# First cross attention with all scores ahead and a mask by difference of exponentials, weights rounded by DVE, norms of element 0 moved up

**Trace summary.** One profiled execution on the slowest core, in us unless ns is written; L12 is line 12 of the kernel. 1 busy time (PEld: TensorE's weight loads), 2 busy tenths in 40 slices (PEclk: granted clock), 3 DMA queues, 4 the chain that ended last, 5 costly groups with the idle time before them and its releaser, 6 DMA issues.

```text
span 1887.9 us, 38209 instructions
## 1 busy us (share of the span) xinstructions
PE 1610.5 (85%) x15417; PEld 870.3 (46%) x15417; DVE 1245.8 (66%) x2208; ACT 893.0 (47%) x1563; POOL 597.2 (32%) x545
## 2 busy tenths in 40 slices
PE   7785355699999999777589899999999999999997
PEld 2543232456655656323154545545455454454543
DVE  5575546666656666332686787867878678786783
ACT  2433122244444443333255565655656556566563
POOL 3355000000000000000174464644646446464461
PEclk8998566799999999777689999999999999999998
DMA  5130001000000000000322132230421413224130
GB/s 208 37 121 1 0 1 37 3 7 19 2 19 20 1 20 2 1 1 1 130 76 105 58 124 74 93 123 22 154 82 53 131 58 110 88 80 131 35 99 12
DMA packets 49517, 110.50 MB, mean 59 GB/s; under 512 B 15168, under 2 KB 20032, under 8 KB 48192
## 3 DMA queue, kind: packets, MB, share of 16 engines
q1 hardware_dynamic: 49344, 108.07, 17.5%
HBM read 28.61 MB, written 0.52 MB: 15 GB/s over the span
## 4 chain that ended last, share of the span: by engine, by line
PE 58%; DVE 18%; POOL 10%; issue 6%; ACT 6%; DMA 1%; DVEq 0%; SPq 0%; POOLq 0%; ACTq 0%
POOL big L593 6%; PE ps L380 6%; PE ps L255 5%; PE ps L266 4%; PE ps L271 4%; PE ps L370 3%; POOL big L578 3%; PE ps L1290 3%; PE ps L1341 3%; PE ps L291 2%; PE ps L1350 2%; PE ps L353 2%; PE ps L1309 2%; PE ps L1683 2%; DVE big L1534 2%
## 5 line engine op out<-in xcount | busy, mean ns | idle before, releaser
L585 POOL TENSOR_TENSOR big<-big 128x512 f32<-128x512 f32 x112 | 146.5, 1308 | 1054.2 <-DMA big<-big 1053.6
L593 POOL TENSOR_TENSOR big<-big,nm 128x384 f32<-128x384 f32 x224 | 182.5, 836 | 171.2 <-DVE nm L565 171.2
L353 PE MATMUL ps<-ident,big 128*128 128x128 f32 x896 | 146.7, 292 | 50.5 <-POOL big L593 38.4
L507 DVE TENSOR_TENSOR big<-ps,big 128x512 f32<-128x512 f32 x224 | 154.1, 688 | 45.3 <-POOL big L586 15.4
L478 ACT ACTIVATE big<-big 128x384 f32<-128x384 f32 x224 | 110.8, 525 | 151.4 <-DVE big L552 151.4
L508 DVE TENSOR_TENSOR big<-ps,big 128x512 f32<-128x512 f32 x224 | 152.7, 682 | 0.0
L586 POOL TENSOR_TENSOR big<-big 128x512 f32<-128x512 f32 x112 | 145.0, 1295 | 0.0
L353 PEld LDWEIGHTS ps<-ident,big 128*128 128x128 f32 x896 | 99.7, 145 | 97.9 <-POOL big L593 89.4
L485 ACT ACTIVATE big<-ps 128x512 f32<-128x512 f32 x224 | 121.8, 587 | 48.4 <-PE ps L353 45.9
L1534 DVE TENSOR_TENSOR big<-ps,fix 128x512 f32<-128x512 f32 x192 | 119.2, 684 | 36.7 <-PE ps L1290 36.3
L549 DVE TENSOR_REDUCE nm<-ps 128x4 f32<-128x384 f32 x224 | 114.2, 552 | 36.8 <-PE ps L339 33.9
(11 more groups left out here) (276 smaller groups left out, 2891.4 us busy)
## 6 DMA issues: line engine op xcount, KB each, us to landing
big<-big SPq DMA_DIRECT2D x224, 256.0 KB, 2.4
big<-big SPq DMA_DIRECT2D x112, 128.0 KB, 2.4
big<-in_F_w SPq DMA_DIRECT2D x6, 1536.0 KB, 8.0
big<-big SPq DMA_DIRECT2D x84, 64.0 KB, 2.0
big<-in_D_w SPq DMA_DIRECT2D x12, 256.0 KB, 3.0
big<-in_F_wo SPq DMA_DIRECT2D x6, 512.0 KB, 3.3
big<-in_F_w SPq DMA_DIRECT2D x6, 341.0 KB, 3.0
big<-in_A_w SPq DMA_DIRECT2D x1, 1536.0 KB, 9.4
```

Source lines behind the costliest of these rows:

```text
L353: last = pe.transpose(ps[:, 4 + h, 128 * j:128 * j + 128], P[:, 2 * (p % 2) + h, at0:at0 + 128], ident[:, :])
L507: dve.tensor_tensor(tmp[:, i, w, :], ps[:, k, :], tb[:, 2 * w, :], ALU.mult).then_inc(*part.mark((key, b, p, 0)))
L585: pool.tensor_tensor(Q[:, p, :], tmp[:, i, 0, :], swp[:, i, 0:T], ALU.add).then_inc(*roped.mark((key, b, p)))
L593: pool.tensor_tensor(v, v, nm[:, p % 3, 16 + 4 * h:20 + 4 * h].unsqueeze(2).to_broadcast([128, 4, KW]), ALU.mult)\
```

**Timings so far.**

- time, median of 3 runs: 1888.91 us (1882.22 to 1891.64)
- profiled execution, its own time: 1889.84 us
- its span: 1887.9 us
- 0.00 to 26.65 us: memsets and norms ahead of A: 26.65 us, PE busy 13.25, DVE 9.63
- 94.60 to 165.40 us: A, element 1: 70.80 us, PE busy 58.90, DVE 48.03
- 178.40 to 215.00 us: B, element 0: 36.60 us, PE busy 10.18, DVE 22.76, ACT 3.92, POOL 12.76
- 215.00 to 251.50 us: B, element 1: 36.50 us, PE busy 14.63, DVE 19.11, ACT 5.38, POOL 0.00
- 251.50 to 320.00 us: weight turns and C: 68.50 us, PE busy 44.47, DVE 43.61

**Task.**

```python
x = x + _L0_attn_ref(_layernorm(x, axis=-1), ...)                    # A
x = x + _L0_xattn_ref(_layernorm(x, axis=-1), ctx_1024, 32, ...)     # B
x = x + _L0_ffn_ref(_layernorm(x, axis=-1), ...)                     # C
x = x + _L1_attn_ref(...)   # D, then E: cross attention, F: depth-6 local attention and FFN
...
# A begins with a second norm:
xn = rms_norm(x)            # x * rsqrt(mean(x * x) + 1e-6), on top of the layernorm
# B, one head of width 128, 154 context rows:
q = query @ Wq.T + bq; k = mem_state @ Wk.T + bk; v = mem_state @ Wv.T + bv
scores = jnp.einsum('btd,bsd->bts', q, k) * scale
vals, idx = jax.lax.top_k(scores, 32)
scores = jnp.full_like(scores, -jnp.inf).at[b_ix, t_ix, idx].set(vals)
attn = jax.nn.softmax(scores, axis=-1)
return jnp.einsum('bts,bsd->btd', attn, v) @ Wo.T + bo
# C: gated FFN, all four operands rounded to 4-bit floats in blocks of 16:
scale = max(|xb|) / 6; q = _GRID[searchsorted(_MID, |xb / scale|)] * sign(xb) * scale
```

**Change tried.** B takes the scores of all eight tiles (two elements by four) out of PSUM by ACT, into one buffer per tile. DVE keeps only the four rounds of maxima. ACT exponentiates the scores before and after the replacement, and POOL subtracts the second from the first. The probabilities aren't normalised: PE multiplies the turned tile also by a matrix of 1/128, ACT inverts that sum with a logarithm and an exponential, and DVE multiplies the context by it. The bias of the values is added after that. The weights of C are scaled and rounded by DVE in A, in pieces after pairs of heads, and turned by PE in B, ahead of the tiles. The norm of B for element 0 runs inside A of element 1, and the norm of C for element 0 at the end of B. The second norm of A is folded into the first by its epsilon and a scale. The two memsets move from DVE to POOL, and the output weights of A move from the second to the third group of loads. The functions not shown of the diff are splits and moves of old code. Removed lines that the listing above shows are left out.

```diff
+        def norm_root_act(act, key, b, bank, eps, scale=1.0):
             act.wait_ge(*full[bank].at((key, b, "var")))
-            step(act, act_step, act.activation(rs[:, b, :], ps[:, bank, :], ACT.Ln, bias=eps5[:, eps:eps + 1]))
+            step(act, act_step, act.activation(rs[:, b, :], ps[:, bank, :], ACT.Ln, bias=eps5[:, eps:eps + 1], scale=scale))
             act.sem_inc(free[bank].mark()[0], 1)
             act.activation(rs[:, b, :], rs[:, b, :], ACT.Exp, scale=-0.5).then_inc(*rooted.mark((key, b)))
+        def norm_act(act, key, b, bank, eps, scale=1.0):
+            norm_sq_act(act, key, b, bank)
+            norm_root_act(act, key, b, bank, eps, scale)
...
+        late_use = ar(4 * T + 2 * T)
+        tab = late_use[:, 0:4 * T].rearrange("p (a b) -> p a b", a=4)
+        knr = late_use[:, 4 * T:6 * T].rearrange("p (a b) -> p a b", a=2)
+        wa, wu, wb = late_use[:, 0:1120], late_use[:, 1120:2240], late_use[:, 2240:2380].rearrange("p (a b) -> p a b", a=2)
+        TILES = B * NT
         a2 = Area()
...
+        qtB = a2(B, T)
+        ktB = a2(B, S)
+        vtB = a2(B, 2, C)
+        sc_ = a2(TILES, S)
+        rem = a2(TILES, S)
+        pe_ = a2(TILES, S)
+        pr_ = a2(TILES, S)
+        m8 = a2(TILES, 40)
+        pt2 = a2(2, 256)
+        ctxo = a2(B, T)
+        rdB = a2(B, T)
...
+        B_SUM, B_DEN, B_Y = (2, 0), (3, 1), (4, 5)
+        def b_qkv_pe(pe, b):
+            pe.wait_ge(*normed.at(("B1", b)))
+            take(pe, 0)
+            pe.matmul(ps[:, 0, :], Bw[:, 0, :], xn[:, b, :], start=True, stop=True).then_inc(*full[0].mark(("B", b, "q")))
+            take(pe, 1)
+            pe.matmul(ps[:, 1, 0:S], Bw[:, 1, :], ctxT[:, b, :], start=True, stop=True).then_inc(*full[1].mark(("B", b, "k")))
+            take(pe, 6)
+            for hf in range(2):
+                last = pe.matmul(ps[0:SH, 6, 128 * hf:128 * hf + 128], ctxT[:, b, SH * hf:SH * hf + SH], Bw[:, 2, :], start=True, stop=True)
+            last.then_inc(*full[6].mark(("B", b, "v")))
+        def b_score_pe(pe, b):
+            pe.wait_ge(*q_ready.at(("B", b)))
+            pe.wait_ge(*k_ready.at(("B", b)))
+            for i, k in enumerate((4, 5)):
+                take(pe, k)
+                for j in range(2):
+                    t = 2 * i + j
+                    last = pe.matmul(ps[:, k, 256 * j:256 * j + S], qtB[:, b, 128 * t:128 * t + 128], ktB[:, b, :], start=True, stop=True)
+                last.then_inc(*full[k].mark(("B", b, "s", i)))
+        def b_turn_pe(pe, n):
+            k = 6 + n % 2
+            pe.wait_ge(*b_prob.at(n))
+            take(pe, k)
+            for hf in range(2):
+                last = pe.transpose(ps[0:SH, k, 128 * hf:128 * hf + 128], pe_[:, n, SH * hf:SH * hf + SH], ident[:, :])
+            last.then_inc(*full[k].mark(("B", n, "t")))
+        def b_values_pe(pe, n):
+            b, t = n // NT, n % NT
+            pe.wait_ge(*b_turn.at(n))
+            if t == 0:
+                pe.wait_ge(*vv_ready.at(("B", b)))
+                take(pe, B_SUM[b], B_DEN[b])
+            for k, w in ((B_SUM[b], lambda hf: vtB[0:SH, b, hf, :]), (B_DEN[b], lambda hf: mean_m[0:SH, :])):
+                for hf in range(2):
+                    last = pe.matmul(ps[:, k, 128 * t:128 * t + 128], w(hf), pt2[0:SH, n % 2, 128 * hf:128 * hf + 128], start=hf == 0, stop=hf == 1)
+                if t == NT - 1:
+                    last.then_inc(*full[k].mark(("B", b, "o")))
+        def b_out_pe(pe, b):
+            pe.wait_ge(*b_ctx.at(("B", b)))
+            take(pe, B_Y[b])
+            pe.matmul(ps[:, B_Y[b], :], Bw[:, 3, :], ctxo[:, b, :], start=True, stop=True).then_inc(*full[B_Y[b]].mark(("B", b, "y")))
         def b_pe(pe):
...
+            b_qkv_pe(pe, 0)
+            b_score_pe(pe, 0)
+            norm_pe(pe, "B1", 1, 7, x[:, cols(1)], (x_new.at(("A", 1)),))
+            b_qkv_pe(pe, 1)
+            b_score_pe(pe, 1)
+            c_w_pe(pe)
+            for n in range(TILES + 1):
+                if n == TILES - 1:
+                    norm_mean_pe(pe, "C1", 0, 4, x[:, cols(0)], (x_new.at(("B", 0)),))
+                if n < TILES:
+                    b_turn_pe(pe, n)
+                if n > 0:
+                    if n == TILES:
+                        norm_var_pe(pe, "C1", 0, 4)
+                    b_values_pe(pe, n - 1)
+                if n == TILES - 2:
+                    b_out_pe(pe, 0)
+            b_out_pe(pe, 1)
...
+        def b_score_act(act, b):
+            for i, k in enumerate((4, 5)):
+                act.wait_ge(*full[k].at(("B", b, "s", i)))
+                n = NT * b + 2 * i
+                act.activation(sc_[:, n:n + 2, :], ps[:, k, :].rearrange("p (j k) -> p j k", j=2)[:, :, 0:S], ACT.Copy).then_inc(*b_score.mark((b, i)))
+                read(act, k, b_score, (b, i))
+        def b_exp_act(act, n):
+            act.wait_ge(*b_top.at(n))
+            act.activation(m8[:, n, 32:33], m8[:, n, 0:1], ACT.Copy, scale=-C ** -0.5).then_inc(*b_neg.mark(n))
+            act.wait_ge(*b_neg.at(n))
+            act.activation(pe_[:, n, :], sc_[:, n, :], ACT.Exp, bias=m8[:, n, 32:33], scale=C ** -0.5)
+            act.wait_ge(*picked.at(n))
+            act.activation(pr_[:, n, :], rem[:, n, :], ACT.Exp, bias=m8[:, n, 32:33], scale=C ** -0.5).then_inc(*b_exp.mark(n))
+        def b_turn_act(act, n):
+            k = 6 + n % 2
+            act.wait_ge(*full[k].at(("B", n, "t")))
+            act.activation(pt2[0:SH, n % 2, :], ps[0:SH, k, 0:256], ACT.Copy).then_inc(*b_turn.mark(n))
+            read(act, k, b_turn, n)
+        def b_inv_act(act, b):
+            act.wait_ge(*full[B_DEN[b]].at(("B", b, "o")))
+            step(act, act_step, act.activation(rdB[:, b, :], ps[:, B_DEN[b], :], ACT.Ln, scale=128.0))
+            act.sem_inc(free[B_DEN[b]].mark()[0], 1)
+            act.activation(rdB[:, b, :], rdB[:, b, :], ACT.Exp, scale=-1.0).then_inc(*b_inv.mark(b))
+        def b_bias_act(act, b):
+            act.wait_ge(*b_normed.at(b))
+            act.activation(ctxo[:, b, :], ctxo[:, b, :], ACT.Identity, bias=Bb[:, 2:3]).then_inc(*b_ctx.mark(("B", b)))
         def b_act(act):
-            for b in range(B):
+            b_qkv_act(act, 0)
+            b_score_act(act, 0)
+            norm_act(act, "B1", 1, 7, 0)
+            b_qkv_act(act, 1)
+            b_score_act(act, 1)
+            c_w_act(act)
+            for n in range(TILES + 1):
+                if n < TILES:
+                    b_exp_act(act, n)
+                else:
+                    norm_sq_act(act, "C1", 0, 4)
+                if n > 0:
+                    b_turn_act(act, n - 1)
+                if n == TILES - 3:
+                    b_inv_act(act, 0)
+                if n == TILES - 2:
+                    b_bias_act(act, 0)
+            b_inv_act(act, 1)
+            norm_root_act(act, "C1", 0, 4, 0)
+            b_bias_act(act, 1)
+        def b_top_dve(dve, n):
+            dve.wait_ge(*b_score.at((n // NT, n % NT // 2)))
+            for r in range(TOPK // 8):
+                src, m = sc_[:, n, :] if r == 0 else rem[:, n, :], m8[:, n, 8 * r:8 * r + 8]
+                if r == 0:
+                    dve.max(m, src).then_inc(*b_top.mark(n))
+                    dve.wait_ge(*b_top.at(n))
+                else:
+                    step(dve, dve_step, dve.max(m, src))
+                if r < TOPK // 8 - 1:
+                    step(dve, dve_step, dve.match_replace(rem[:, n, :], m, src, -3e38))
+                else:
+                    dve.match_replace(rem[:, n, :], m, src, -3e38).then_inc(*picked.mark(n))
+        def b_norm_dve(dve, b):
+            dve.wait_ge(*b_inv.at(b))
+            dve.wait_ge(*full[B_SUM[b]].at(("B", b, "o")))
+            dve.tensor_tensor(ctxo[:, b, :], ps[:, B_SUM[b], :], rdB[:, b, :], ALU.mult).then_inc(*b_normed.mark(b))
+            read(dve, B_SUM[b], b_normed, b)
         def b_dve(dve):
...
+            norm_sub_dve(dve, "B1", 1, 7, x[:, cols(1)])
+            for n in range(TILES):
+                b_top_dve(dve, n)
+                if n == 0:
+                    norm_mul_dve(dve, "B1", 1)
+                if n == TILES - 3:
+                    b_norm_dve(dve, 0)
+                if n == TILES - 2:
+                    out_dve(dve, "B", 0, Bb[:, 3:4], B_Y[0])
+            norm_sub_dve(dve, "C1", 0, 4, x[:, cols(0)])
+            b_norm_dve(dve, 1)
+            norm_mul_dve(dve, "C1", 0)
+            out_dve(dve, "B", 1, Bb[:, 3:4], B_Y[1])
+        def b_pool(pool):
+            for n in range(TILES):
+                pool.wait_ge(*b_exp.at(n))
+                pool.tensor_tensor(pe_[:, n, :], pe_[:, n, :], pr_[:, n, :], ALU.subtract).then_inc(*b_prob.mark(n))
...
         def w_scale_dve(dve):
             dve.wait_ge(third_in, 16 * THIRD)
...
+            step(dve, dve_step, fp4_scale(dve, Cw, 70, wb))
+        def w_spread_dve(dve):
+            step(dve, dve_step, dve.tensor_tensor(Wv(), Cw, wide(wb[:, 1, :], 70), ALU.mult))
+        def w_unit_dve(dve):
```

(171 more changed lines are left out.)

86 lines of the change are left out of this document (10 added, 76 removed).

**Predicted.** The prediction took a loop of waits over DVE, ACT and PE to bound B, with DVE selection setting the pace afterwards. Its sum was 1889 - 43 (A to C) - 8 (second norm) + 3 (pieces in A) = 1841 us, range 1828 to 1855.

**After the run.** Change in run time: -2.5%.

The changed kernel takes 1840.61 us (median of 4 runs, 1839.32 to 1845.15) against 1887.18 us before (4 runs, 1882.22 to 1891.64): a ratio of 0.9753, 95% interval 0.9736 to 0.977, 46.6 us faster. The forecast was 1841.0 us.

The account below looks back on a forecast made before the run.

Parts of the forecast that it names:

- Second norm: Ahead of A: without it and with memsets off DVE, the first rotary product starts near 18, saving about 8 us.
- Pieces in A: In A: weight pieces and norm steps lengthen its loop, which has under a microsecond of DVE slack per pair; 3 us charged.
- A to C: From the end of A to the first quantising step of C: 98.2 us becomes 54.5 us, saving about 43 us.
- First selection: Start of B: projection, scores and copy take 5.5 us until DVE's first selection.
- Selections: In B: DVE's rounds of maxima for eight tiles at 3.1 us each take 25 us.
- DVE's norm and output steps: In B: norm and output steps on DVE take 2.5 us.
- Stalls in DVE's fixed order: In B: DVE waits 8.5 us for element 0's output, which hangs on ACT and PE behind tiles 5 and 6.
- Tail: End of B, after the last tile: exponential, subtraction, turn, values, inverse and projection take 10 us.
- Norm of element 1: Between the last tile's tail in B and C's first quantising step: this norm takes 3 us.
- DVE selection should set the pace: In B: with only maxima on DVE and buffers for all tiles, selection bounds the loop at about 3.1 us per tile.
- The slower way that the forecast feared: ACT, POOL and DVE pieces delay tiles and pairs: B keeps 8.2 us, A grows 20 us, about 1900 us; slower: 0.01.
- eight tiles at 8.2 us each against eight at 3.1 us: In B: the loop of waits has a period of 8.18 us per tile; selection alone would take 8 x 3.1 = 25 us.

**Why the prediction was right, and which of its steps were not.**

**Main cause.** The kernel became 46.6 us faster (1887.18 to 1840.61 us) because waits and norms that stood between the blocks left the path around the cross attention. The stretch from the output of A to the first quantising step of C fell from 99.10 to 58.20 us, 40.9 us. Four parts were measured one at a time. Putting the two norms of element 0 back behind their blocks costs the changed kernel 13.7 us of this stretch. Issuing the scores ahead, alone, takes 12.5 us off the kernel before. Taking POOL's rounding away takes 8.4 us off it. Putting the mask's five DVE instructions back costs the changed kernel 4.8 us. These sum to 39.4 us; they were measured on two different kernels, so the near match with 40.9 is support and not proof of additivity. Not measured alone is that the projections and scores of both elements now come ahead of all tiles; in the kernel before DVE waited 6.00 us for the output projection of element 0 and 2.79 us more for the first scores of element 1. The other gain is the second norm of A, 8.2 us ahead of A, and 3.3 us are given back in A.

**Second norm: 8 us forecast, 8.2 measured.** The forecast said that the first rotary product would start near 18 us once the second norm and the memsets left the way to it. The first rotary product moved from 26.65 to 18.43 us. With the second norm of A put back alone it returned to 25.78 us and the kernel took 1849.11 us.

**Pieces in A: 3 us charged, 3.3 measured.** The charge was for the weight pieces and norm steps that DVE now does inside A. From its first rotary product to its last output A takes 141.14 us instead of 137.85. The norm steps moved into A aren't what lengthens it: with the norms of element 0 put back between the blocks, element 1 of A took 72.11 us, with the norm of B inside it 71.72. What the forecast didn't see is that the weight pieces also hold POOL. POOL's pair of scalings (L605) takes 1.61 us, and 2.58 us where a piece of the weights runs on DVE beside it. No run leaves the pieces out, so how much of the 3.3 us this makes isn't shown.

**A to C: 43 us forecast, 40.9 measured.** The forecast counted the new stage in terms, from 0.93 us behind the start of A's output. First selection after 5.5 us: 4.2 measured. Selections 25 us: 23.8. DVE's norm and output steps 2.5 us: about 2.5. Stalls in DVE's fixed order 8.5 us: 11.9 (6.35, 5.22 and 0.34). Tail 10 us: 12.9. Norm of element 1, 3 us: 2.0. The sum of 54.5 came out as 57.3. The two mis-sized terms are the stalls and the tail; they held 6.3 us more than charged, and three smaller ones 3.5 us less. Of the 2.9 us that the tail was too short, 1.7 have a measured cause: in program order the variance product and the logarithm and exponential of the norm of C stand inside it, and with the norms of element 0 put back behind their blocks, first selection to last output took 48.67 us instead of 50.38. The rest isn't separated.

**The step that failed: "DVE selection should set the pace".** It doesn't. With thirteen us of DVE work put back into the tiles, the kernel became 6.5 us slower and the stretch 4.8 us longer, as the waits took up the rest. The trace has DVE idle for 6.35 us after tile 5 while PE works through the values of tiles 0 to 3 at 2.13 us each, less than the 2.97 us that DVE took to pick a tile. PE is behind because it began late: tile 0 was picked at 167.75 us, ACT's first exponential came at 177.43 us, after its copies of the scores of element 1 and of the turned weights of C. That order is read from the trace; no run moves those copies. PE also did this work at a granted clock of 0.50, the 1.2 GHz level (180 to 190 us), as the kernel before did in B. The forecast time stood up all the same, since its sum also charged the stalls. That charge was real: with DVE's two steps for element 0 put after all selections the kernel takes 1832.53 us, 8.1 us less than the change, about 7.4 us of it by that edit. The slower way that the forecast feared, a loop that keeps 8.2 us a tile, didn't come.

**Luck in the number.** That 1841 and 1840.61 us lie so close is partly chance. The stretch from A to C saved 2.1 us less than the forecast 43 us, which was itself rounded down from 98.2 - 54.5 = 43.7. Inside it errors of +6.3 and -3.5 us offset each other. And the kernel before stood at 1887.18 us and not at the 1889 from which the forecast subtracted.

**The baseline was read too broadly.** The forecast set eight tiles at 8.2 us each against eight at 3.1 us. The 8.18 us, 199.82 to 208.00, is the distance between two turns (L774) with a 3.01 us wait of DVE for scores between them. The chain of the kernel before shows the next turn after 2.40 us:

```profile
208.00 0.72 PE ps L774 x2
209.18 1.22 PE ps L781 x4
210.40 0.44 PE ps L774 x2
```

Only two of an element's four tiles have that wait, four in all, and issuing the scores ahead, which takes these waits away, gave 12.5 us, not 8 x 5.1 = 41. The sum was right because it used the measured 98.2 us of the stretch, not the period.

**Missed in the old trace: 8.4 us of contention.** The forecast had no term for POOL's rounding beside DVE; it listed the mask and its scaling only as work that leaves DVE. For tile 0 that work was mostly waiting for POOL, 1.20, 2.59 and 1.51 us instead of 0.31, 0.32 and 0.30, and the norm's multiply ahead of it 4.11 instead of 0.69. With POOL's rounding left out of the kernel before, the stretch took 90.72 us instead of 99.10. The change removes this by moving the rounding, whatever is done to the mask.

**What to carry to other kernels.**

When engines run fixed programs, price a rearrangement by walking the new order and charging each wait; then test whether an engine is the pace by putting work back into its waits. A period read between two events holds for those events: count the waits of a stage before multiplying. Work put on a second engine "in the shade" isn't always free: POOL's rounding cost DVE's chain 8.4 us here.

**What the runs showed of the hardware.**

DVE and POOL block each other for whole instructions. In the kernel before, a DVE multiply of 128x512 with both inputs in SBUF started at 174.41 us, 0.15 us after a POOL instruction of 3.99 us, and ended 0.27 us after it, at 4.11 us instead of 0.69:

```profile
174.26 3.99 POOL L868 TENSOR_SCALAR big<-big 128x1120 f32<-128x1120 f32 x1
```
```profile
174.41 4.11 DVE L156 TENSOR_TENSOR xn<-xc,rs 128x512 f32<-128x512 f32 x1 [3.51 <-ACT rs L171]
```

It wasn't the first DVE instruction beside the rounding: the two subtractions of the norm at 165.43 and 170.23 us, with one input in SBUF and one in PSUM, kept 0.69 and 0.68 us, and the multiply at 169.62 us, which began 0.01 us ahead of a POOL instruction, kept 0.69 us.

The Trainium skill, SBUF — State Buffer, section "Who interferes with whom", says that a DVE instruction with two SBUF inputs contends with a POOL instruction that reads SBUF, that one in a 2-port mode contends with POOL too, where whichever issues first holds the shared pair of ports for its whole instruction and the other is blocked, and that a DVE instruction with at most one SBUF input outside those modes does not contend. The trace agrees on both sides: the products with two SBUF inputs (L156, L825, L827) and the scaling (L830, 1.51 us instead of 0.30) were held until POOL's instruction ended; beside POOL the maxima (0.32 us), the replacements (0.30 us), the reduction (0.31 us) and the copy out of PSUM (0.30 us) kept their durations.

POOL is held by DVE too. In A of the changed kernel, timeline of POOL:

```profile
114.22 1.27 POOL L597 TENSOR_TENSOR big<-big 128x512 f32<-128x512 f32 x1 [0.84 <-DMA big<-big]
115.44 1.76 POOL L598 TENSOR_TENSOR big<-big 128x512 f32<-128x512 f32 x1
```

and of DVE:

```profile
114.63 1.45 DVE L972 TENSOR_SCALAR big<-big 128x1120 int32<-128x1120 int32 x1
116.12 1.68 DVE L973 TENSOR_SCALAR big<-big 128x1120 f32<-128x1120 f32 x1
```

They take turns: DVE's first ends 0.59 us after POOL's first (115.49 us), POOL's second ends 1.12 us after DVE's first (116.08 us) and takes 0.5 us more than the 1.27 us of the first, and DVE's second ends 0.60 us after that.
